# FFN of a mixture of experts: the slot's first matrix loaded from DRAM by expert number instead of copied by ScalarE, with a 3:1 split of the evacuation

## What was changed

W1 no longer lies in SBUF. SyncE reads the slot's expert number and loads that expert's matrix (256 KB) from DRAM into one of three buffers W1s, in the same queue as the xg loads and ahead of the xg load of the same slot. The load of slot s waits until H of slot s-3 is done and until the matrix of slot s-2 has landed. ScalarE's copies are gone; it evacuates three of the four chunks of the hidden layer and VectorE one. The three chunks lie in one PSUM bank, the fourth in the next. SyncE's loop over slots is unrolled.

```diff
-        W1 = sb("W1", [D, NE, MLP])
-        W1s = sb("W1s", [D, 2, MLP])
+        W1s = sb("W1s", [D, 3, MLP])
...
         def hidden(par, c):
-            return S4[:, 2 * par + c // 2, (c % 2) * P:(c % 2 + 1) * P]
+            return S4[:, 2 * par + c // 3, (c % 3) * P:(c % 3 + 1) * P]
...
@block.sync
-            sp.dma_start(W1[:, :, :], W1_in.rearrange("e d m -> d e m")).then_inc(w_loaded, 16)
...
-                def load(s, par):
+                def load_w(s):
+                    e = sp.value_load(expert[0:1, bass.ds(s, 1)], min_val=0, max_val=NE - 1)
+                    waits(sp, f["h"], s - 2)
+                    waits(sp, f[f"w{s % 2}"], 16 * (s // 2))
+                    sp.dma_start(W1s[:, s % 3, :], W1_in[bass.ds(e, 1), :, :].squeeze(0)).then_inc(f[f"w{s % 2}"], 16)
+
+                def load(s):
                     at = sp.value_load(row[0:1, bass.ds(s, 1)], min_val=0, max_val=ROWS - P)
                     waits(sp, f["xgT"], s - 1)
-                    sp.dma_start(xg[:, par, :], rows[bass.ds(at, P), :]).then_inc(f[f"in{par}"], 16)
-                load(0, 0)
-                load(1, 1)
-                with sp.Fori(1, SLOTS // 2) as k:
-                    load(k * 2, 0)
-                    load(k * 2 + 1, 1)
-                load(SLOTS - 1, 0)
+                    sp.dma_start(xg[:, s % 2, :], rows[bass.ds(at, P), :]).then_inc(f[f"in{s % 2}"], 16)
+                for s in range(2):
+                    load(s)
+                    load_w(s)
+                for s in range(2, SLOTS):
+                    load_w(s)
+                    load(s)
...
# VectorE
-                        for c in range(MC // 2, MC):
+                        for c in range(3, MC):
...
# ScalarE
-                def weights(s, par):
-                    e = act.value_load(expert[0:1, bass.ds(s, 1)], min_val=0, max_val=NE - 1)
-                    act.copy(W1s[:, par, :], W1[:, bass.ds(e, 1), :].squeeze(1)).then_inc(f["w"], 1)
-                weights(0, 0)
-                weights(1, 1)
...
-                        for c in range(MC // 2):
+                        for c in range(3):
...
-                    if live(s) and live(s + 2):
-                        weights(s + 2, par)
...
# TensorE
-                        pe.wait_ge(f["w"], s + 1)
+                        if isinstance(s, int):
+                            pe.wait_ge(f[f"w{par}"], 16 * (s // 2 + 1))
+                        else:
+                            pe.wait_ge(f[f"w{par}"], (s - par) * 8 + 16)
...
-                            last = pe.matmul(hidden(par, c), W1s[:, par, c * P:(c + 1) * P], xgT[:, par, :],
+                            last = pe.matmul(hidden(par, c), W1s[:, turn_at % 3, c * P:(c + 1) * P], xgT[:, par, :],
                                              start=True, stop=True)
```

More of the change, by code:

```diff
@@ L224, in build @@
                          "table", "padded", "scat0", "scat1",
-                         "in0", "in1", "xt", "xgT", "w", "h", "hTa", "hTd", "y", "yo",
+                         "in0", "in1", "xt", "xgT", "w0", "w1", "h", "hTa", "hTd", "y", "yo",
                          "out0", "out1", "x")})
@@ L597, in _ @@
                     a_step(b, hp, b % 2, b > 0, True)
-            dve.wait_ge(w_loaded, 96)
+            dve.wait_ge(w_loaded, 80)
             with dve.Fori(0, 2) as h:
@@ L1381, in _ @@
                     a_step(b, hp, b % 2, b > 0, True)
-            pe.wait_ge(w_loaded, 96)
+            pe.wait_ge(w_loaded, 80)
             with pe.Fori(0, 2) as h:
```

## The program it belongs to

```python
logits = x_flat @ w_gate + b_gate
probs = jax.nn.softmax(logits, axis=-1)
route_p = jnp.max(probs, axis=-1)
route_idx = jnp.argmax(probs, axis=-1)
h = jnp.einsum('nd,edm->enm', x_flat, W1) + b1[:, None, :]     # W1: 8 x 128 x 512
h = jax.nn.relu(h)
y = jnp.einsum('enm,emd->end', h, W2) + b2[:, None, :]         # W2: 8 x 512 x 128
out = y[route_idx, jnp.arange(n)] * route_p[:, None]
```

## Baseline

| what | value |
|---|---|
| time, three runs | 500.9, 502.43, 503.65 us (median 502.43) |
| the profiled execution, and its span in the trace | 505.05 us, 503.2 us |
| busy: TensorE matmul, VectorE, ScalarE, GpSimd | 427.2, 314.2, 232.3, 214.5 us |
| first FFN: H matmuls from, to the return of the outputs | 159.0 us, about 212 us |
| second FFN: first and last weight load of H | about 436 us, 487.8 us |
| TensorE matmul busy in 165 to 210 us, and in 440 to 485 us | 43.3 of 45 us, 42.6 of 45 us |
| granted TensorE clock in 165 to 210 us (share of full speed) | 1.00 |
| moved by DMA in 165 to 210 us, in windows of 15 us | 65, 59, 51 GB/s |
| the load of all W1, 2,048 KB, from issue to landing | 10.2 us |

### Its profile

How to read it: one execution, slowest core, us unless ns; L and a number is a source line. 1 busy time by engine, 2 the same in 40 slices (tenths; PEclk the granted TensorE clock), 3 DMA queues, 4 the chain that set the end, 5 groups by cost and what they waited for, 6 DMA issues and landing times.

```text
span 503.2 us, 15672 instructions
## 1 busy us (share of the span) xinstructions
PE 427.2 (85%) x5250; PEld 331.5 (66%) x5251; DVE 314.2 (62%) x1173; ACT 232.3 (46%) x565; POOL 214.5 (43%) x312
## 2 busy tenths in 40 slices
PE   8898899998658999976769999989888988699990
PEld 8666588776447999854546556655565657498980
DVE  4765578888645555369466568568876446455553
ACT  2667556666403555211225656756554420155540
POOL 5434335555721444424634635643722333234441
PEclk9989999998857999988658999999989575889996
DMA  8999700000001222130000000000000000112216
GB/s 233 303 233 346 217 3 14 12 11 11 19 16 33 59 64 62 37 84 1 2 2 1 1 1 3 0 0 0 1 2 7 18 22 22 37 45 64 63 47 177
DMA packets 44339, 28.60 MB, mean 57 GB/s; under 512 B 7200, under 2 KB 40480, under 8 KB 44288
## 3 DMA queue, kind: packets, MB, share of 16 engines
q1 hardware_dynamic: 38096, 20.83, 15.0%
q0 software_dynamic: 2496, 5.13, 2.8%
q10 hardware_dynamic: 3696, 1.97, 1.4%
HBM read 12.76 MB, written 15.16 MB: 55 GB/s over the span
## 4 chain that ended last, share of the span: by engine, by line
PE 58%; DVE 14%; issue 11%; ACT 5%; DMA 5%; DVEq 3%; POOL 2%; SPq 0%; another core or an unknown queue 0%; POOLq 0%; ACTq 0%
PE S L1436 7%; PE S L1344 6%; PE bank L1303 5%; PE bank L1446 5%; PE bank L1320 3%; PE bank L1476 3%; PE bank L1559 2%; PE bank L1468 2%; PE bank L1570 2%; PE bank L1249 2%; PE S L1276 2%; PE S L1530 2%; PE bank L1330 2%; PE S L1529 2%; DMA slots<-yo,token 2%
## 5 line engine op out<-in xcount | busy, mean ns | idle before, releaser
L916 ACT ACTIVATE E<-S,nmax 128x256 f32<-128x256 f32 x128 | 59.1, 475 | 43.9 <-DVE nmax L541 37.3
L1149 POOL DMA_INDIRECT slots<-yo,token x46 | 44.1, 958 | 74.3 <-DVE yo L697 55.3
L1012 ACT ACTIVATE E<-S 128x1536 f32<-128x1536 f32 x32 | 46.4, 1451 | 27.2 <-PE S L1535 25.8
L1108 POOL TENSOR_TENSOR vs<-Va,rden 128x512 f32<-128x512 f32 x32 | 33.3, 1041 | 55.6 <-DVE rden L576 48.0
L1436 PE MATMUL S<-xgT,W1s 128*128 128x128 f32 x368 | 53.0, 289 | 1.7 <-DVE xgT L683 1.3
L1446 PE MATMUL bank<-W,hT 128*128 x368 | 49.2, 277 | 0.2
L1436 PEld LDWEIGHTS S<-xgT,W1s 128*128 128x128 f32 x368 | 46.2, 197 | 4.7 <-issue 2.6
L973 ACT ACTIVATE hT<-S,b 128x128 f32<-128x128 f32 x92 | 28.8, 364 | 43.1 <-PE S L1436 42.1
L757 DVE TENSOR_REDUCE nm<-bank 128x2 f32<-128x512 f32 x64 | 41.0, 682 | 9.9 <-PE bank L1502 9.8
L1446 PEld LDWEIGHTS bank<-W,hT 128*128 128x128 f32 x368 | 45.2, 194 | 0.5 <-issue 0.5
L541 DVE TENSOR_REDUCE nmax<-S 128x4 f32<-128x1024 f32 x32 | 39.0, 1218 | 10.0 <-PE S L1344 9.2
(11 more groups left out here) (181 smaller groups left out, 989.7 us busy)
## 6 DMA issues: line engine op xcount, KB each, us to landing
rows<-zeros SPq DMA_DIRECT2D x1, 8768.0 KB, 30.8
xg<-rows SPq DMA_DIRECT2D x46, 64.5 KB
W<-in_L_ffn_W SPq DMA_DIRECT2D x1, 2048.0 KB, 10.2
x<-in_L_attn_a_x SPq DMA_DIRECT2D x4, 256.0 KB, 5.6
yg<-slots SPq DMA_DIRECT2D x8, 128.0 KB, 3.1
yg<-slots ACTq DMA_DIRECT2D x8, 128.0 KB, 3.6
slots<-yo,token POOLq DMA_INDIRECT x46
yg<-in_select SPq DMA_DIRECT2D x1, 512.0 KB, 7.5
```

Source lines behind the costliest of these rows:

```text
L916: last = act.activation(E[:, hp, h, c, :], S[hp % 2][:, h, c * T:(c + 1) * T], ACT.Exp, bias=nmax[:, hp, k:k + 1], accum_out=den[:, hp, k: ...
L1012: act.activation(Eb[:, q % 2, :, :], S4[:, 0:3, :], ACT.Exp, scale=SCALE_B).then_inc(bs["exp"], 1)
L1149: pool.indirect_dma_start(out=y_dram, out_offset=bass.IndirectOffsetOnAxis(token[:, turn_at, :], 0), in_=yo[:, turn_at % 2, :], in_offset=None
```

## Forecast, written ahead of the run

The prediction took nearly full TensorE as the bound in the FFN stages, with about 4 us idle to win. Minus 3.5 and plus 2 made about 1.5 us less: 501 us, within 495 to 509.

## Measured

New time over old: 1.037, so slower.

The changed kernel takes 523.79 us (median of 10 runs, 518.96 to 529.4) against 503.9 us before (10 runs, 500.38 to 510.16): a ratio of 1.037, with a 95% interval of 1.032 to 1.042. It is slower. The medians are of all runs, the ratios here only of each kernel's runs within 1.5% of its fastest, so the two can differ.

The account below looks back on a forecast made before the run.

Parts of the forecast that it names:

- TensorE is nearly full in the FFN stages: FFN stages: TensorE busy 43.3 and 42.6 of 45 us at full clock, leaving about 4 us to win, slightly more at entries.
- the ScalarE copy is off the path: FFN slots: the ScalarE copy that goes, 618 ns a slot, was said to be off the path.
- VectorE's lost evacuation brings 3 to 4 us: VectorE loses one 343 ns evacuation a slot; a sooner xgT copy cuts TensorE's waits in both FFNs: minus 3 to 4 us.
- ScalarE's third chunk costs nothing: ScalarE's third chunk ends some 1.1 us after H, Y starts more than 2 us after it: no cost.
- The matrix costs the xg load up to 1.3 us of transfer: xg load queue: 256 KB more a slot means up to 1.3 us of transfer in a step of about 2.1 us.
- the sooner xgT copy pays for most of it: xg loads: issuing them sooner was expected to pay for most of the matrix's transfer of up to 1.3 us.
- At each entry plus 1 us: Each FFN's entry: the first matrix comes after the table, not from an early copy; plus 1 us twice.
- The strongest way to the other side: xg lands behind the matrix in every slot, 0.2 us late in some 40 slots, giving 510 us.

## Afterwards

### Why the prediction was wrong

The prediction was 501 us, within 495 to 509, and the change takes 523.8 us against 503.9, a ratio of 1.037 (1.032 to 1.042).

**The main cause** is where the second load of a slot went in SyncE's program: ahead of xg, the load of the slot's rows, which has the least lead. The matrix is issued only when H (the four matmuls of the hidden layer) of three slots before is done: 0.17 us after its end in the median. The xg issue follows 1.09 us later, TensorE transposes xg 2.47 us after that, and then comes the H on which the matrix of two slots later waits. With the transpose and H this ring takes about 5.1 us for two slots. So the median step grew from 2.08 to about 2.6 us, and TensorE's waits for xg from 4.4 to 20.0 us over both FFN stages.

Close behind lies a second limit, SyncE's own time. A load whose address is a run-time number occupies SyncE for 1.1 us (0.27 us of register load, 0.33 us of issue, the rest register instructions and gaps), and two of them take 2.2 us, more than the 2.08 us that a slot took before.

Either limit alone is enough for most of the loss. With xg put first, and the register load left in, the ratio was 1.030 (1.023 to 1.036), with steps of 2.40 and 2.46 us. With the matrix first, but its expert's number fixed at build so that its register load is gone, it was 1.039 (1.028 to 1.050), with steps of 2.54 and 2.48 us. With both changed and all the traffic kept the time was 506.6 us, ratio 1.003 (0.998 to 1.009), steps 2.20 and 2.09 us: nearly all of the loss is gone. And with SyncE's added program alone put on the kernel before, moving 256 bytes a slot, it was 521.8 us, ratio 1.040 (1.031 to 1.049); there SyncE's program sets the pace, with steps of 2.42 and 2.39 us. So SyncE has to get through a slot within a step, and the matrix's wait and issue must not stand ahead of xg.

The Trainium skill's page "DMA: Bandwidth & Descriptors", section "Latency and other measured facts", puts a floor of about 600 ns under a `tensor_load`. The instruction of that name took 270 ns here (median, the expert's number in the changed kernel), so that figure does not hold for it by itself; with the register instructions and gaps behind it, 0.76 us pass between the end of one issue and the start of the next (186.43 to 187.19 us in the chain of waits of the changed kernel).

**Point by point.**

- *TensorE is nearly full in the FFN stages, so at most some 4 us are to be won, and the ScalarE copy is off the path.* No run speaks against this bound: the shortest stages measured, 111.1 us together with the 3:1 split alone, are 2.0 us below those of before. The full clock holds for the first FFN; in the second it was 0.90 from 440 to 455 us. The copy's going won nothing that a run shows, and a full engine is the one that loses when a load is late.
- *VectorE's lost evacuation brings 3 to 4 us.* Not shown. With the 3:1 split alone on the kernel before, the median of all 12 runs was 502.43 us, against 502.72 us without it; the ratio of 0.991 (0.986 to 0.996) rests on the four shortest of the 12. In the trace the waits for the xgT copy fell by 1.4 us, but the median step stayed at 2.07 and 2.08 us.
- *ScalarE's third chunk costs nothing.* Nearly right: TensorE waited for ScalarE's hT for 0.5 us in all in the changed kernel.
- *The matrix costs the xg load up to 1.3 us of transfer, and the sooner xgT copy pays for most of it.* This is the step that failed. The load was priced by its bytes alone, and its place ahead of xg at nothing more. Cutting it to an eighth of its bytes left the time at 519.2 us, ratio 1.029 (1.023 to 1.035). What was missing in the sum is the wait for H that now stands ahead of the xg issue, and SyncE's time, 1.1 us a load. The sooner xgT copy cannot pay for it either: in the changed kernel the xg issue no longer waited for that copy but for SyncE to get there. All waits that the trace finds for SyncE in the first FFN's slots, 7.7 us, were for H, ahead of the matrix.
- *At each entry plus 1 us.* Mis-sized, and a third of what the stages lost. From the first to the fifth transpose the first FFN took 6.66 us before and 12.52 us after, the second 9.01 and 12.78 us: plus 5.9 and 3.8 us. SyncE issued the first four loads at 151.43, 152.57, 153.68 and 154.77 us, 1.1 us apart, where before only the first two xg loads stood there. In the first FFN, besides, TensorE waited for the first matrix for 1.6 us, and the granted clock was 0.50, the lower level of 1.2 GHz, in the ten microseconds that followed, where the kernel before had 0.87 and 1.00. Windows of the kernel before, then of the changed one (PE busy, PEld, VectorE, ScalarE, GpSimd, granted clock, DMA share, GB/s):

```profile
155.00:160.00 5.00, 3.70 (x18) 2.81 (x17) 1.17 (x6) 1.09 (x2) 0.00 (x0) 0.87 0.10 27
160.00:165.00 5.00, 4.38 (x39) 4.08 (x37) 3.04 (x13) 3.12 (x8) 0.76 (x1) 1.00 0.16 39
```

```profile
155.00:160.00 5.00, 2.89 (x12) 2.49 (x13) 0.71 (x5) 0.88 (x3) 0.00 (x0) 0.50 0.67 172
160.00:165.00 5.00, 5.00 (x25) 5.00 (x25) 1.28 (x6) 0.88 (x3) 0.46 (x1) 0.50 0.32 91
```

- *The strongest way to the other side: xg 0.2 us late in some 40 slots, 510 us.* The right place, xg behind the matrix, but the wrong size, and mostly for another reason than the transfer: the step grew by 0.5 us, not 0.2, by the wait and the issue ahead of xg, and the entries came on top.

**What stays open.** What the traffic costs by itself is not settled: with an eighth of the bytes the ratio was 1.029 (1.023 to 1.035) and with all of them 1.037 (1.032 to 1.042), and these intervals touch. No run took the matrix's wait for H away and left its place ahead of xg, so the shares of that wait, of the issue and of the bytes in the ring are read from the traces alone. With xg first, one slot took SyncE a mean of 2.5 us, of which 2.1 to 2.2 us were its own program and about 0.35 us rests; why it rests there is shown in part only. And one term is in no sum: in the five traces of kernels that no longer load all eight W1 (2,048 KB) at the start, the first FFN begins at 152.1 to 154.7 us, in the three that do at 155.8 to 158.1 us. Whether that load is the reason no run tests, but it fits that the kernel with xg first and no register load for the matrix loses 5.3 us in its stages and less in its time.

### What to carry to other kernels

An engine that only issues loads is a serial resource like any other: count its time for each load (register load, address arithmetic, waits, issue), not only the bytes, and compare the sum for one step with the step. In one program order the load with the least lead goes first, and a load that waits for something late must not stand ahead of it, or its wait, its issue and the other load's landing close into a ring that sets the step. A busy table that leaves issuing out shows none of this; the times between issues in the queue's timeline do.

### What the hardware showed unexpectedly

- A load by a run-time number kept SyncE for 1.1 us, one with a fixed address for 0.45 us; the issue itself took 0.33 us and 0.37 us.
- Moving 256 KB more in each slot, 163 and 164 GB/s in two windows of the first FFN instead of 51 to 65, lengthened the two stages by only 5.3 us, from 113.1 to 118.4, where the xg load went first and SyncE had no register load for the matrix (ratio 1.003).
- In the changed kernel a wait of TensorE for 1.6 us at the entry of the first FFN was followed by ten microseconds at a granted clock of 0.50.
